# Folding the output projection of an attention layer into its values, and moving halves, maxima and a layer norm

## The chip, the cores and the metric

The kernel runs on all 8 cores of one Trainium2 chip. Each core works on its own 4 of the 32 sequences of the input (256 tokens of 128 channels each); nothing passes between cores. The metric is the device time of the slowest core in microseconds.

## The reference

Six residual updates follow one another on `x` (32 x 256 x 128, fp32). In order: a gated feed-forward layer ("ffn"), a one-head attention ("attn0"), ffn again, a ternary layer ("tern"), a 16-head attention ("attn1", 64 wide per head), and tern again:

```python
x = x + 0.5 * ffn0(layernorm(x))
x = x + attn0(layernorm(x))
x = x + 0.5 * ffn0(layernorm(x))
x = x + 0.5 * (layernorm(x) @ (ternary(weight) * alpha).T + bias)
x = x + attn1(layernorm(x))
x = x + 0.5 * (layernorm(x) @ (ternary(weight) * alpha).T + bias)

# attn1, per sequence and head: q, k, v = x @ W_qkv + b;  k = k + pos_enc
out = softmax(q @ k.T / 8) @ v      # 256 x 256 scores, 64 wide
out = out.reshape(256, 1024) @ W_out + b_out
# attn0: one head over 128 channels; its result is read as 128 x 256 (swapped axes,
# reshaped) before @ w_proj.T + b_proj
```

## The kernel before, in words

Each core holds its 4 sequences ("batches") in SBUF as `x`, 128 partitions x 2 tokens x 128 channels per batch. The kernel has two parts.

**The start.** Four chains, one per batch, each run five layers: ffn, attn0, ffn, tern and "split", which normalises `x` for attn1 and cuts it into a high part `x_hi` (fp32r, TensorE's fast kind of fp32) and a rest `x_lo`. A layer norm is statistics (L379) and moments on VectorE (DVE), the reciprocal deviation `rstd` on POOL (L389, L391), the scaling on DVE (L396) and a turn on TensorE (PE). In attn0, ScalarE (ACT) takes the exponentials, PE turns the probabilities, multiplies them with the values (L562), ACT divides by the sums (L600), PE projects (L570) and DVE adds to `x` (L621). In tern, normalised and turned tokens are multiplied with the ternary weights (L647) and added (L666).

**The loop.** attn1 is 32 pairs of heads, 8 pairs per batch, software-pipelined over each other. For pair n:

- keys and queries: three products of 128x256 each (L1061 to L1063), high and low parts; the sum of keys, bias and position code goes to `k_sum` by DVE (L1335). ACT cuts off the high half of keys (L1256) and queries (L1264), DVE the rest of queries (L1322), POOL the rest of keys (L1351), each in two pieces of 64 partitions, written straight into `qk_parts`, which has a buffer for each of the 8 pairs of a batch. A pair of DMAs (L1381, on SP's queue) copies each high half to the other 64 partitions.
- maxima: `row_max`, two products per head (L1079), into PSUM bank 2, which both heads of a pair share; DVE reduces them (L1283) into `nm1`; PE turns the four columns (L1085), ACT copies them (L1244), and two DMAs (L1388) put them as rows into `q_rest`, so that the scores come out with the maximum taken off.
- scores: four products of 128x256 per head (L1100, L1101); exponentials on ACT (L1218); `weigh`, four fp32 products per head of the exponentials with 96 columns (L1116): 64 of values and 32 of ones, which give the sums. DVE takes reciprocals (L1272) and multiplies (L1275).
- "misc" work between: values (L1163 to L1165, 4 parts of three 512-column products per batch), turns of the outputs (L1172, four per two pairs, with an ACT copy, L1235), the product with `W_out` (L1122, 16 of 128x128 per batch, 64 in all), the update of `x`, and the last tern layer (L1191, L1311) with the store (L1395).

A planner in the kernel (a list scheduler with a table of durations and ranks, `STARTS` to `PART_US`) fixes the order of the instructions of every engine when the program is built. Where its plan leaves PE a gap in the start, `keep_warm` puts products of the unit matrix (L1034, 57 of them); 25 more stand ahead of the last tern layer (L1186).

## Time and profile before

| | us |
|---|---|
| runs of the kernel before | 243.93, 244.3, 248.45 (median 244.3) |
| the profiled execution's own time | 244.05 |
| its span, first to last instruction, slowest core | 241.4 |
| outside the span | 2.65 |
| PE busy | 228.9 (95% of the span) |
| DVE, ACT, POOL busy | 160.4, 151.2, 89.4 |

The profile names the cause of each idle stretch and follows back the chain of work that ended last: 87% of it are PE's own instructions. "Busy" of PE counts the overlap of pipelined products once only, the trace shows each plain fp32 product as two instructions (so the four products of one head's weighing as x8; turns and fp32r products as one each), and an instruction shown with 0.27 us of duration follows the one before it after much less; what one costs is read from the distance of two starts.

### The profile page before, as it was taken

What the parts mean: (1) busy time and instruction counts of PE and PEld (TensorE: products, weight loads), DVE (VectorE), ACT (ScalarE), POOL (GpSimd) and SP (SyncE); (2) the same over time, 40 slices, a digit from 0 to 9 for tenths busy, and PEclk for the clock granted to TensorE, in tenths of its full rate; (3) what the DMA queues carried; (4) which work ended last, traced back from release to release, by engine and by line L of the source; (5) the groups of instructions that cost most, each with busy time, mean ns of one, the idle gap of its engine ahead of it and who ended that gap; (6) DMA issues with size and microseconds to landing.
All of it is one profiled execution on the core that took longest, in us unless ns stands there. A gap on an engine that the chain in (4) does not pass through costs nothing.

```text
span 241.4 us, 6841 instructions; the slowest of 8 cores (239.9 to 241.4 us)
## 1 busy us (share of the span) xinstructions
PE 228.9 (95%) x1798; PEld 216.0 (89%) x1798; DVE 160.4 (66%) x429; ACT 151.2 (63%) x354; POOL 89.4 (37%) x143
## 2 busy tenths in 40 slices
PE   6899999898899999999999999999999999999983
PEld 6688798778789999999999999999999999999972
DVE  4667478679998875869757766665876666654131
ACT  5355782589885778686657787763887786334200
POOL 3474247646765322345323323322333322220002
PEclk9799999999999999999999999999999999999999
DMA  4871000013221312111320222221032321100000
GB/s 123 185 231 46 1 3 1 1 46 87 58 57 40 74 44 51 44 47 44 72 63 18 65 53 68 70 68 44 5 87 48 90 67 44 47 2 0 25 0 22
DMA packets 13771, 12.91 MB, mean 53 GB/s; under 512 B 1646, under 2 KB 13608, under 8 KB 13608
## 3 DMA queue, kind: packets, MB, share of 16 engines
q1 hardware_dynamic: 13588, 12.42, 20.9%
q8 instruction: 16, 0.26, 0.4%
q14 instruction: 19, 0.16, 0.2%
q10 hardware_dynamic: 148, 0.07, 0.1%
HBM read 3.49 MB, written 0.52 MB: 17 GB/s over the span
## 4 chain that ended last, share of the span: by engine, by line
PE 87%; issue 4%; ACT 3%; POOL 2%; DVE 2%; POOLq 0%; DVEq 0%; ACTq 0%
PE bank L1116 24%; PE bank L1100 7%; PE bank L1101 6%; PE bank L1079 6%; PE bank L1122 6%; PE bank L1172 3%; PE bank L1061 3%; PE bank L1062 3%; PE bank L1063 3%; PE bank L1034 2%; PE bank L409 2%; PE bank L457 2%; PE bank L451 2%; PE bank L458 2%; PE bank L463 2%
## 5 line engine op out<-in xcount | busy, mean ns | idle before, releaser
L1351 POOL TENSOR_TENSOR qk_parts<-k_sum,qk_parts 64x256 fp32r<-64x256 f32 x64 | 46.7, 730 | 72.8 <-ACT qk_parts L1256 67.6
L1116 PE MATMUL bank<-v,p 128*128 128x96 f32 x512 | 64.7, 274 | 0.1
L1116 PEld LDWEIGHTS bank<-v,p 128*128 128x128 f32 x512 | 61.5, 191 | 1.7 <-issue 0.9
L1283 DVE TENSOR_REDUCE nm<-bank 128x2 f32<-128x512 f32 x64 | 44.0, 688 | 24.5 <-PE bank L1079 24.0
L1218 ACT ACTIVATE p<-bank 128x512 f32<-128x512 f32 x64 | 35.8, 595 | 19.3 <-PE bank L1101 18.4
L1100 PE MATMUL bank<-qk_parts 128*128 128x256 f32 x128 | 34.4, 298 | 0.1
L1264 ACT ACTIVATE qk_parts<-bank,bqkv 64x256 fp32r<-64x256 f32 x64 | 30.0, 469 | 5.1 <-PE bank L1063 2.9
L1101 PE MATMUL bank<-qk_parts 128*128 128x256 f32 x128 | 32.3, 281 | 0.0
L1322 DVE SCALAR_TENSOR_TENSOR qk_parts<-bank,bqkv,qk_parts 64x256 fp32r<-64x256 f32 x64 | 30.6, 479 | 1.7 <-ACT qk_parts L1264 0.6
L1079 PE MATMUL bank<-qk_parts 128*128 128x256 f32 x128 | 28.9, 307 | 0.1
L1256 ACT CAST qk_parts<-k_sum 64x256 fp32r<-64x256 f32 x64 | 25.9, 404 | 2.6 <-DVE k_sum L1335 1.1
L389 POOL TENSOR_SCALAR var_eps<-moments 128x2 f32<-128x2 f32 x24 | 5.6, 232 | 55.1 <-DVE moments L384 54.6
L1100 PEld LDWEIGHTS bank<-qk_parts 128*128 128x128 f32 x128 | 24.2, 189 | 1.4 <-issue 0.5
L1101 PEld LDWEIGHTS bank<-qk_parts 128*128 128x128 f32 x128 | 24.3, 190 | 0.2
L1079 PEld LDWEIGHTS bank<-qk_parts 128*128 128x128 f32 x128 | 20.0, 190 | 1.0 <-issue 0.4
L396 DVE TENSOR_SCALAR xn<-x,moments,rstd 128x128 f32<-128x128 f32 x48 | 16.4, 383 | 6.4 <-POOL rstd L391 6.2
L1061 PE MATMUL bank<-x_hi,wqk_hi 128*128 128x256 f32 x64 | 19.2, 300 | 0.4 <-DVE k_sum L1335 0.4
L1335 DVE SCALAR_TENSOR_TENSOR k_sum<-bank,bqkv,pos 128x256 f32<-128x256 f32 x32 | 15.4, 480 | 5.9 <-PE bank L1063 5.6
L391 POOL TENSOR_TENSOR rstd<-var_eps,minus_half 128x2 f32<-128x2 f32 x24 | 17.0, 710 | 3.6
L1062 PE MATMUL bank<-x_lo,wqk_hi 128*128 128x256 f32 x64 | 18.0, 281 | 0.0
L1063 PE MATMUL bank<-x_hi,wqk_lo 128*128 128x256 f32 x64 | 17.9, 280 | 0.0
L1244 ACT CAST m_rows<-bank 4x128 fp32r<-4x128 f32 x32 | 8.1, 254 | 15.3 <-PE bank L1085 14.7
(137 smaller groups left out, 416.7 us busy)
## 6 DMA issues: line engine op xcount, KB each, us to landing
qk_parts<-qk_parts SPq DMA_DIRECT2D x64, 128.0 KB, 2.5
outputs<-in_L_attn_W_qkv SPq DMA_DIRECT2D x1, 1536.0 KB, 12.7
qk_parts<-m_rows SPq DMA_DIRECT2D x64, 1.0 KB
wout<-in_L_attn_W_out SPq DMA_DIRECT2D x1, 512.0 KB
out<-x SPq DMA_DIRECT2D x4, 128.0 KB, 1.9
x<-in_x SPq DMA_DIRECT2D x1, 384.0 KB, 5.3
w_raw<-in_L_attn_w_qkv SPq DMA_DIRECT2D x1, 192.0 KB, 4.4
x<-in_x SPq DMA_DIRECT2D x1, 128.0 KB, 2.1
```

The costliest lines, as they stand in the source:

```text
L1061: eng.matmul(out, wqk_hi[:, z, cols], x_hi[:, t.b, :], start=True, stop=False)
L1062: eng.matmul(out, wqk_hi[:, z, cols], x_lo[:, t.b, :], start=False, stop=False)
L1079: mm = eng.matmul(halves(MAX_BANK, S)[:, j, :], q_twice[:, par, t.pr, j * P:(j + 1) * P], k_parts[:, par, t.pr, :], start=True, stop=True)
L1100: eng.matmul(out, k_parts[:, par, t.pr, keys], q_twice[:, par, t.pr, :], start=True, stop=False)
L1101: mm = eng.matmul(out, k_ones[:, par, t.pr, keys], q_rest[:, par, t.pr, :], start=False, stop=True)
L1116: mm = eng.matmul(o_pair()[:, par, j, :], p1[:, t.slot, par, c, j * P:(j + 1) * P], v1[:, c, 2 * t.pr + par, :], start=(c == 0), stop=(c = ...
L1218: eng.activation(p1[:, t.slot, par, :, :], halves(S_BANK[par], S), ACT.Exp, scale=ATTN1_SCALE).then_inc(q["exp_ready"], 1)
L1256: eng.copy(k_ones[r, par, t.pr, :], k_sum[r, t.slot, :]).then_inc(q["k_hi_ready"], 1)
L1264: eng.activation(q_twice[r, par, t.pr, :], banks[Q_BANK][r, 0:S], ACT.Identity, bias=bqk[r, 0, t.pr:t.pr + 1]).then_inc(q["q_hi_ready"], 1)
L1283: eng.tensor_reduce(nm1[:, t.slot, par * J:(par + 1) * J], halves(MAX_BANK, S), AX_X, ALU.max, negate=True).then_inc(q["max_ready"], 1)
L1322: eng.scalar_tensor_tensor(out=q_rest[r, par, t.pr, :], in0=banks[Q_BANK][r, 0:S], scalar=bqk[r, 0, t.pr:t.pr + 1], in1=q_twice[r, par, t. ...
L1351: eng.tensor_tensor(k_parts[r, par, t.pr, :], k_sum[r, t.slot, :], k_ones[r, par, t.pr, :].bitcast(F32), ALU.subtract).then_inc(q["k_lo_re ...
```

## The change

1. **Folded projection.** In the start, the values' weights are multiplied with `W_out` head by head (`vo_turn`, `vo_pe`: 8 turns and 16 products of 64 rows; 4 ACT copies and 4 DVE subtractions split the result into `wvo_hi` and `wvo_lo`). A head's values are then 128 wide and its weighed sum is already its part of the output. `VW` goes from 96 to 129 (one column of ones), the values come in 8 parts per batch where there were 4, and the turns of the outputs, their copies and the products with `W_out` go. Each head's result is divided and added to `x`: even heads by DVE (a reciprocal and two multiply-adds of 128x128), odd heads by ACT (two scaled copies) and POOL (an add into `odd_sum`), the last pair of a batch by DVE. From pair 9 on, odd heads have PSUM bank 7 of their own.
2. **Halves.** Each high half and rest is one 128x256 instruction into `halves_of`, in natural layout; then SP's queue carries two "cross" DMAs (128 KB each, 1 KB runs) and two "place" DMAs (256 KB each, 4 KB runs) per pair. `qk_parts` has 4 slots where it had 8 buffers; a slot is refilled once the scores of four pairs before have been computed.
3. **Maxima.** The reduction writes columns of `nm1` in fp32r, of which two products with the unit matrix (66x128) make rows 64 and 0 of bank 2; ACT copies each row (1x256) into `q_rest`. No DMA.
4. **attn0.** The probabilities are not turned. Their product with `w_proj` divided by the sums (`mix`: DVE makes `share`, a reciprocal and a 128x128 scaling per half) is then multiplied with the values; divide and project go.
5. **tern.** The tokens are turned unnormalised, beside the statistics; the mean is taken off in the ternary weights (centred in the start), and `rstd` is applied in the update (two multiply-adds). The bias of attn1 moves into `odd_sum`.
6. **Plan.** The planner's numbers change and it plans four times. Its gaps get no warming products any more (57 before, 0 now); those ahead of the last tern layer stay.

PE, a stretch of the loop: where the second maxima (L1079, here L1211), the weighing, the turn of the maxima (L1085, here L1220) and the misc work stand. Before:

```order
L1116 MATMUL bank<-v,p 128x96 x4
L1079 MATMUL bank<-qk_parts 128x256 x2
L1116 MATMUL bank<-v,p 128x96 x4
L1172 MATMUL bank<-ident,outputs 128x128 x4
L1100 MATMUL bank<-qk_parts 128x256
L1101 MATMUL bank<-qk_parts 128x256
L1100 MATMUL bank<-qk_parts 128x256
L1101 MATMUL bank<-qk_parts 128x256
L1085 MATMUL bank<-ident,nm 4x128
```

And of the change:

```order
L1211 MATMUL bank<-qk_parts 128x256 x2
L1193 MATMUL bank<-x_hi,wqk_hi 128x256
L1194 MATMUL bank<-x_lo,wqk_hi 128x256
L1195 MATMUL bank<-x_hi,wqk_lo 128x256
L1235 MATMUL bank<-qk_parts 128x256
L1236 MATMUL bank<-qk_parts 128x256
L1235 MATMUL bank<-qk_parts 128x256
L1236 MATMUL bank<-qk_parts 128x256
L1257 MATMUL bank<-v,w_raw 128x129 x4
L1220 MATMUL bank<-ident_r,nm 66x128 x2
```

Between the second maxima and the turn there now stand the queries, one head's scores and one weighing (`w_raw` is the storage of the exponentials); the misc work of turns is gone.

DVE, two reductions of maxima and what stands between them, before:

```order
L1283 TENSOR_REDUCE nm<-bank 128x2
L1272 RECIPROCAL rden<-bank 128x4
L1275 TENSOR_TENSOR outputs<-bank,rden 128x2x2x64
L1283 TENSOR_REDUCE nm<-bank 128x2
L1335 SCALAR_TENSOR_TENSOR k_sum<-bank,bqkv,pos 128x256
L1322 SCALAR_TENSOR_TENSOR qk_parts<-bank,bqkv,qk_parts 64x256 x2
```

And of the change:

```order
L1411 TENSOR_REDUCE nm<-bank 128x2
L1431 SCALAR_TENSOR_TENSOR k_sum<-bank,bqkv,pos 128x256
L1419 SCALAR_TENSOR_TENSOR halves_of<-bank,bqkv,halves_of 128x256
L1392 RECIPROCAL rden<-bank 128x2
L1411 TENSOR_REDUCE nm<-bank 128x2
L1392 RECIPROCAL rden<-bank 128x2
L1398 SCALAR_TENSOR_TENSOR x<-bank,rden,x 128x128 x2
```

The sum, one rest of 128x256 (two of 64x256 before) and a reciprocal now stand ahead of the second reduction of a pair.

PE at the end of the program, before:

```order
L1116 MATMUL bank<-v,p 128x96 x8
L1122 MATMUL bank<-wout,outputs 128x128 x6
L1172 MATMUL bank<-ident,outputs 128x128 x4
L1122 MATMUL bank<-wout,outputs 128x128 x4
L1186 MATMUL bank<-ident 128x128 x25
L409 MATMUL bank<-ident,xn 128x128 x2
L1191 MATMUL bank<-wT,xT 128x128 x2
```

And of the change:

```order
L1257 MATMUL bank<-v,w_raw 128x129 x8
L1290 MATMUL bank<-ident 128x128 x25
L1293 MATMUL bank<-ident,x 128x128 x2
L1298 MATMUL bank<-wT,xT 128x128 x2
```

After the last weighing, only the unnormalised turn and the ternary product are left to PE.

The core of the diff:

```diff
-G = 2
+G = 4
-VW = 96
+VW = C + 1
-WARM_GAP, WARM_SHARE = 0.109, 0.409
+WARM_GAP, WARM_SHARE = 0.649, 0.043
+SLOTS = 4
+M_ROWS = 66
+M_ROW = (64, 0)
+APART_FROM = 9
...
+        def vo_pe(i):
+            def run(pe):
+                half, par = divmod(i, 2)
+                r = slice(par * D, (par + 1) * D)
...
+                for k in range(HALF_PAIRS):
+                    mm = pe.matmul(banks[VO_BANK][:, k * P:(k + 1) * P], wvT[r, half * HALF_PAIRS + k, :],
+                                   wout[r, half * HALF_PAIRS + k, :], start=True, stop=True)
...
-                elif step == "turn probs":
+                elif step == "mix":
...
+                        eng.wait_ge(q["share_ready"], J * s + j + 1)
                         for c in range(J):
-                            mm = eng.transpose(halves(A, S)[:, c, j * P:(j + 1) * P],
-                                               prob[:, s, j * S + c * P:j * S + (c + 1) * P], ident[:, :])
+                            mm = eng.matmul(halves(A, S)[:, c, j * P:(j + 1) * P],
+                                            prob[:, s, j * S + c * P:j * S + (c + 1) * P],
+                                            shares[:, s, j * C:(j + 1) * C], start=True, stop=True)
...
-                elif step == "project":
-                    eng.wait_ge(q["o_copied"], J * (s + 1))
...
+        def tern_update(dve, q, s, y):
+            dve.wait_ge(q["y_ready"], s + 1)
+            dve.wait_ge(q["rstd"], s + 1)
+            dve.wait_ge(q["bias_added"], s + 1)
+            for j in range(J):
+                dve.scalar_tensor_tensor(out=x[:, s, j, :], in0=y[:, j, :], scalar=rstd[:, s, j:j + 1],
+                                         in1=x[:, s, j, :], op0=ALU.mult, op1=ALU.add).then_inc(q["updated"], 1)
...
             def turn_maxima(t):
                 eng.wait_ge(q["max_ready"], 2 * (t.n + 1))
-                eng.transpose(banks[MAX_BANK][0:2 * J, 0:P], nm1[:, t.slot, :], ident[:, :]).then_inc(q["mT_ready"], 1)
+                for j in range(J):
+                    mm = eng.matmul(banks[MAX_BANK][0:M_ROWS, j * P:(j + 1) * P], nm1[:, t.slot, j, :], ident_r[:, :],
+                                    start=True, stop=True)
+                mm.then_inc(q["mT_ready"], 1)
...
-                    eng.wait_ge(m_placed[t.slot], 32 * (t.n // 2 + 1))
+                eng.wait_ge(q["mT_copied"], 2 * t.n + par + 1)
...
-                    eng.copy(m_rows[:, t.slot, :], banks[MAX_BANK][0:2 * J, 0:P]).then_inc(q["mT_copied"], 1)
+                    wait(eng, q["scores_ready"], 2 * (t.n - SLOTS + 1))
+                    for par, row in enumerate(M_ROW):
+                        eng.copy(q_rest[row:row + 1, par, t.at, :],
+                                 banks[MAX_BANK][row:row + 1, 0:S]).then_inc(q["mT_copied"], 1)
...
+                eng.reciprocal(rden1[:, t.slot, par, :], o_head(t, par)[:, :, C]).then_inc(q["rden_ready"], 1)
...
+                for j in range(J):
+                    eng.scalar_tensor_tensor(out=x[:, t.b, j, :], in0=o_head(t, par)[:, j, 0:C],
+                                             scalar=rden1[:, t.slot, par, j:j + 1], in1=x[:, t.b, j, :],
+                                             op0=ALU.mult, op1=ALU.add).then_inc(q["x_added"], 1)
...
+                    for par in range(2):
+                        r = HALF[par]
+                        eng.dma_start(qk_parts[r, par, t.at].rearrange("p i c -> p (i c)").bitcast(F32),
+                                      halves_of[r, t.at].rearrange("p i c -> p (i c)").bitcast(F32)).then_inc(placed[t.at], 16)
```

## Rows read from the trace of the kernel before

**Rows 1.** The head of the page: span, and busy time of each engine.

```profile
span 241.4 us, 6841 instructions; the slowest of 8 cores (239.9 to 241.4 us)
PE 228.9 (95%) x1798; PEld 216.0 (89%) x1798; DVE 160.4 (66%) x429; ACT 151.2 (63%) x354; POOL 89.4 (37%) x143
```

**Rows 2.** Windows: length, busy PE PEld DVE ACT POOL, clock, DMA share, GB/s.

```profile
0.00:10.00 10.00, 6.64 (x30) 5.61 (x31) 5.24 (x20) 4.38 (x6) 2.89 (x14) 0.93 0.57 140
10.00:20.00 10.00, 9.95 (x63) 8.77 (x62) 6.45 (x25) 5.01 (x14) 6.80 (x9) 0.90 0.74 205
120.00:160.00 40.00, 40.00 (x336) 38.99 (x335) 27.57 (x62) 29.11 (x64) 12.27 (x19) 1.00 0.24 58
```

**Rows 3.** Timeline of PE in the loop: start, duration, instruction, count.

```profile
122.94 1.03 PE L1116 MATMUL bank<-v,p 128*128 128x96 f32 x8
123.80 0.27 PE L1085 MATMUL bank<-ident,nm 128*4 128x128 f32 x1
...
125.05 1.95 PE L1122 MATMUL bank<-wout,outputs 128*128 128x128 f32 x16
126.75 0.48 PE L1079 MATMUL bank<-qk_parts 128*128 128x256 f32 x2
...
129.79 0.60 PE L1172 MATMUL bank<-ident,outputs 128*128 128x128 f32 x4
130.15 0.48 PE L1079 MATMUL bank<-qk_parts 128*128 128x256 f32 x2
...
133.26 0.40 PE L1163 MATMUL bank<-wv_hi,x_hi 128*128 128x512 f32 x1
133.50 0.40 PE L1164 MATMUL bank<-wv_lo,x_hi 128*128 128x512 f32 x1
```

**Rows 4.** Groups of PE by line: count, busy us, mean ns, idle before.

```profile
L1122 PE MATMUL bank<-wout,outputs 128*128 128x128 f32 x128 | 16.4, 276 | 1.2 <-ACT outputs L1235 1.2
L1172 PE MATMUL bank<-ident,outputs 128*128 128x128 f32 x64 | 9.6, 273 | 0.0
```

**Rows 5.** Line L1085: count, shortest/mean/longest ns, first and last start.

```profile
L1085 PE MATMUL bank<-ident,nm x32: 269/272/273, 59.7 to 221.8; 128*4 128x128 f32 x32
```

**Rows 6.** Timeline: maxima on DVE and ACT; two ACT copies; bracket: idle, releaser.

```profile
124.22 0.26 ACT L1244 CAST m_rows<-bank 4x128 fp32r<-4x128 f32 x1 [0.28 <-PE bank L1085]
127.41 0.69 DVE L1283 TENSOR_REDUCE nm<-bank 128x2 f32<-128x512 f32 x1 [0.91 <-PE bank L1079]
...
42.38 0.37 ACT L583 COPY work<-bank 128x256 f32<-128x256 f32 x1 [1.62 <-PE bank L539]
42.65 0.38 ACT L586 COPY work<-bank 128x256 f32<-128x256 f32 x1
```

**Rows 7.** Group of the rest of queries on DVE.

```profile
L1322 DVE SCALAR_TENSOR_TENSOR qk_parts<-bank,bqkv,qk_parts 64x256 fp32r<-64x256 f32 x64 | 30.6, 479 | 1.7 <-ACT qk_parts L1264 0.6
```

**Rows 8.** DMA issues: count, size of each, median us to landing.

```profile
qk_parts<-qk_parts SPq DMA_DIRECT2D x64, 128.0 KB, 2.5
```

**Rows 9.** Timeline of the start, first chain: attn0, tern, the loop's first product.

```profile
25.33 0.63 ACT L600 ACTIVATE work<-bank,rden 128x128 f32<-128x128 f32 x2 [0.57 <-PE bank L562]
26.10 0.68 PE L570 MATMUL bank<-wT,work 128*128 128x128 f32 x4 [0.43 <-ACT work L600]
...
36.17 0.49 DVE L379 BATCH_NORM_STATS2 stats<-x 128x6 f32<-128x128 f32 x2
38.39 0.60 DVE L396 TENSOR_SCALAR xn<-x,moments,rstd 128x128 f32<-128x128 f32 x2 [0.42 <-POOL rstd L391]
41.48 0.42 DVE L666 TENSOR_TENSOR x<-x,bank 128x256 f32<-128x256 f32 x1 [0.20 <-PE bank L647]
...
47.28 0.37 PE L1061 MATMUL bank<-x_hi,wqk_hi 128*128 128x256 f32 x1
```

**Rows 10.** Timeline of the end: the last weighing and the last store.

```profile
227.72 1.92 PE L1116 MATMUL bank<-v,p 128*128 128x96 f32 x16
239.29 0.34 SPq L1395 DMA_DIRECT2D out<-x  x1
```

More of the change, by code:

```diff
@@ L772, in misc_before @@
             return None
-        def last_normed(t):
-            if PAIRS - 1 in (last_output(t, 0) or ()):
-                return NB - 1
-            use = misc_use(t, 0)
-            return use[2] if use and use[:2] == ("output", OUT_LAST) else None
-        STAGE = {"keys": 0, "queries": 0, "sums": 0, "split keys": 0, "split queries": 0, "rest of keys": 0,
-                 "rest of queries": 1, "place again": 1, "maxima 0": 3, "maxima 1": 3, "turn maxima": 3,
-                 "turned maxima": 3, "place maxima": 3, "scores 0": 5, "scores 1": 5, "exp 0": 5, "exp 1": 5,
-                 "weigh even": 5, "weigh odd": 6, "norm": 6}
@@ L786, in macaron_kernel @@
[L786 to L792 removed]
+        STAGE = dict(zip(("keys", "queries", "sums", "split keys", "split queries", "rest of keys",
+                          "rest of queries", "cross", "place", "maxima 0", "maxima 1", "turn maxima", "turned maxima",
+                          "scores 0", "scores 1", "exp 0", "exp 1", "weigh even",
+                          "weigh odd", "even", "odd", "divide odd", "add odd"), STAGES))
@@ new lines, in macaron_kernel @@
+        PART_US = {("pe", "maxima"): 0.236, ("pe", "weigh"): 0.9, ("pe", "scores"): 0.475, ("pe", "keys"): 0.354,
+                   ("pe", "queries"): 0.354, ("pe", "turn"): 0.13,
+                   ("act", "exp"): 0.59, ("act", "turned"): 0.8, ("act", "split"): 0.45, ("act", "misc"): 0.59,
+                   ("dve", "rest"): 0.48, ("dve", "maxima"): 0.69, ("dve", "even"): 0.9, ("dve", "odd"): 0.15, ("act", "divide"): 0.6, ("pool", "add"): 0.75,
+                   ("dve", "finish"): 0.91, ("dve", "sums"): 0.48,
+                   ("dve", "tern"): 0.7,
+                   ("pool", "rest"): 0.75, ("pool", "deviation"): 1.05, ("pool", "bias"): 0.75, ("sp", "place"): 1.3, ("sp", "cross"): 1.36,
@@ L841, in misc_ready @@
         def misc_ready(engine, t, place):
-            use, last = misc_use(t, place), last_output(t, place)
-            if use is None:
-                if engine == "dve":
-                    return misc_done("pe", ("last", PAIRS - 1, NB - 1))
-                return max(misc_done("act", ("turn", last[-1] // 2, NB - 1)),
-                           done("dve", "rest of queries", NB * PAIRS - 1), done("dve", "sums", NB * PAIRS - 1))
-            what, part, b = use
+            what, part, b = misc_use(t, place)
@@ L927, in macaron_kernel @@
-        ATTN0_W, TERN_W, SPLITS, BIASES, ZEROS = range(NB, NB + 5)
+                free_at = odd_done(n - 1) if apart(t) else done("dve", "even", n)
+                if n == APART_FROM:
+                    free_at = max(free_at, *(layer_end(s, END) + HOPS["dve"] for s in range(NB)))
+                return max(done("act", "exp 1", n), free_at)
+            if name == "even":
+                return done("pe", "weigh even", n)
+            if name == "odd" and on_dve(t, 1):
+                return max(done("pe", "weigh odd", n), done("pool", "add odd", n - 1))
@@ L934, in macaron_kernel @@
-                 ("pool", "rest of keys"), ("pool", "deviation", "bias"),
-                 ("sp", "place again"), ("sp", "place maxima"), ("sp", "store")]
-        LOOP = NB + 5
+                 ("dve", "rest of queries"), ("dve", "maxima 0", "maxima 1"), ("dve", "even", "odd"),
+                 ("dve", "misc 0", "finish"), ("dve", "sums"),
+                 ("pool", "rest of keys"), ("pool", "add odd"), ("pool", "bias", "deviation"),
+                 ("sp", "cross"), ("sp", "place"), ("sp", "store")]
@@ L937, in macaron_kernel @@
+        LOOP = NB + 7
         CHAINS = LOOP + len(PARTS)
@@ L1021, in macaron_kernel @@
+        best, first = None, order
+        for _ in range(PLANS):
+            end, starts = latest(plan(first))
+            if best is None or end < best[0]:
+                best = end, {name: list(steps) for name, steps in chain_steps.items()}
+            first = lambda s, starts=starts: starts[s, place[s]]
+        chain_steps.update(best[1])
         warm = {}
         at, seen = 0.0, False
-        for k, (begin, s, layer, step) in enumerate(chain_steps["pe"]):
+        for k, (begin, s, layer, step, us) in enumerate(chain_steps["pe"]):
```

874 lines of the change are left out of this document (458 added, 416 removed).

## The prediction

> **What bounds the kernel now.** I read the page's busy shares first [rows 1]: TensorE (PE) works 95% of the span, the next engine (VectorE, DVE) 66%. A share is only a mean, so the windows come next: over 40 us in the middle of the loop PE is busy for all 40.00, at a granted clock of 1.00, while DVE has 27.57, ACT 29.11 and POOL 12.27 [rows 2]. There is no wait to remove there; in the loop only the number and price of PE's products count, so long as no other ring becomes longer. The first 20 us differ: clock 0.93 and 0.90, DMA share up to 0.74 [rows 2]. The timeline of the first chain shows the loop's first product at 47.28 [rows 9], and the timeline of the end 9.65 us from the end of the last weighing (227.72 + 1.92 = 229.64) to the store at 239.29, with hardly any product in it [rows 10]. So there are three stages with three limits: latency, PE, latency. The sum is made against the profiled execution, 244.05 us, which is 0.25 below the median of the runs (244.3); of it 2.65 lie outside the span.
>
> **Loop: products removed.** A duration in the trace includes overlap, so I price by the distance of starts. Sixteen L1122 take 126.75 - 125.05 = 1.70, 0.106 each; four L1172 take 0.36, 0.09 each [rows 3]. There are 128 and 64 of them [rows 4]: 13.6 + 5.8 = 19.4. Of this about 1.2 lie in the tail (eight late outputs and a turn) and are counted there: **-18.2**. Where PE is never idle, all of it is on the path.
>
> **Loop: products added.** Values: four more parts in each of four batches, three 512-column products each, at 133.50 - 133.26 = 0.24 [rows 3]: 16 x 3 x 0.24 = **+11.5**. The turn of the maxima is two fp32r products of 128 columns instead of one turn; no row shows that form. By columns of the 512-column row it is next to nothing more, 0; by whole fp32 products (two instructions of 0.107 each [rows 3]) 32 x (2 x 0.214 - 0.09) = 10.8. I take one instruction of 0.1 for the second, 32 x 0.1 = **+3.2**: fp32r rows are nearest, and their columns alone are too few to count.
>
> **Loop: weighing at 129 columns.** 64 heads' weighings of 0.86 each [rows 3] go from 96 to 129 columns. The bounds are 0 and a price by columns, 64 x 0.86 x 33/96 = +18.9. I take **0**: in rows 3, 96 columns (0.107) and 128 columns (0.106) of the same type have the same distance, so the columns are not what these products wait for. The Trainium skill ("TensorE: Matmul & The Clock Gate", section "Back-to-back issue gap") gives the gap of an isolated product as growing with its columns; by that the sum would be 18.9 higher. The rows at 96 and 128 columns don't agree with it here, though no row shows 129.
>
> **Loop: the maxima ring.** Both heads share bank 2, so a pair is a ring: maxima 0, reduction, maxima 1, reduction, turn, copies, next maxima 0. Its rows: a reduction begins 0.66 after its products (127.41 against 126.75) and lasts 0.69; the copy of the turned rows begins 0.42 after the turn (124.22 against 123.80) [rows 6]. Two ACT copies, as there now are, take 42.65 + 0.38 - 42.38 = 0.65 [rows 6], against 0.26 for the one copy of before. Bare, that is 2 x (0.66 + 0.69 + 0.15) + 0.42 + 0.65 + 0.15 = 4.2 us. PE's own work per pair is about 4.8 (18 products of 256 columns for keys, queries, maxima and scores at 0.12, half of the 0.24 for 512; two weighings 1.72; a value part 0.72; the turn 0.2). But the order now puts a sum, a rest and a reciprocal (0.48 [rows 7], 0.48, 0.2) ahead of the second reduction of a pair, and after laying one period out by hand the ring closes at 4.9 to 5.0. I charge 0.1 us for each of 31 pairs, **+3.1**; the bounds are 0 (the planner's order fits) and 0.25 each, 7.8.
>
> **Loop: what goes beside it.** DVE loses one rest per pair (64 instructions of 0.48 become 32 [rows 7]) and the multiplication, and gains two multiply-adds and a reciprocal; ACT loses two splits and the turns' copies and gains two scaled copies, a row copy and more value copies. Both keep a third of the window free [rows 2], so 0, but they shift by some tenths, which is in the ring's 0.1. POOL loses 32 rests and gains an add: 0. **DMAs**: per pair SP issues four of 768 KB together instead of two of 256 KB. In the window 58 GB/s took a share of 0.24 [rows 2]; 512 KB more per 5 us are some 100 GB/s more, a share of about 0.65. A transfer of 128 KB lands in 2.5 [rows 8]; the place DMAs of 256 KB may take 5, or twice that beside others. Slots come free four pairs ahead, some 20 us, so 0, with **+1** for slower SBUF accesses beside the traffic (my guess; bounds 0 and 3). The DMA of the maxima goes: nothing waited for it where PE was full.
>
> **Start.** In tern, the first chain loses everything between statistics and update but the deviation: before 41.90 - 36.17 = 5.73 [rows 9]; now statistics to deviation 38.39 - 36.17 = 2.2 and an update of 0.6: **-2.9**. In attn0, divide and project go (26.78 - 25.33 = 1.45 [rows 9]) and the second share comes in (0.7): **-0.8**. Of this 3.7 the loop sees less: PE is busy for 9.95 of 10 us from 10 to 20 [rows 2], largely with the other chains, and what of theirs isn't done when the loop starts is done in it. I keep some 40%, **-1.5** (bounds 0 and -3.7). The `vo` work (8 turns and 16 fp32 products, 8 x 0.09 + 32 x 0.107 = 4.1) lies where PE waits for chains, in the place of the 57 warming products that go: 0; without cover +4.1.
>
> **The clock at the start.** At 0.90 to 0.93 [rows 2] the clock falls to its lower level (1.2 of 2.4 GHz) for a part of it even with the warming products. Without them, the stages up to 47 us could run lower. About 14 product steps like L570's 0.68 [rows 9], a good third of it pipeline, stand on the first chain's path, some 0.45 of clocked work each; at half the clock this is +6. Bounds 0 and 6; **+1**, as other chains fill most gaps (9.95 of 10 busy from 10 to 20 [rows 2]). The Trainium skill (same page, "What's actually happening") says the throttled state is the default and that activity lifts it; by that alone the removal speaks for the 6. The trace has the clock back at 1.00 in the middle.
>
> **Drain and tail.** From the last turn (221.8 [rows 5]) to the end of the last weighing 7.84 passed, with six late outputs (12 x 0.106 = 1.3, counted above) between. Now the row copies, four score products, exponentials and weighings of both heads remain, about 4.5 by the rows of the ring: **-2**. From there to the store, 9.65 before. Now: reciprocal and two multiply-adds (0.9 with a hop), statistics to deviation 2.2 [rows 9], an update of 0.6 and 0.4 to the store, 4.1; the turn and product of tern run beside the statistics: **-5.5**.
>
> **Sum.** -18.2 + 11.5 + 3.2 + 0 + 3.1 + 1 - 1.5 + 1 - 2 - 5.5 = -7.4: **236.6 us**, about 3% faster. The likeliest one's own range is 232 to 241.
>
> **Rivals.**
>
> *Everything fits.* No stall of the ring (-3.1), no contention (-1), no clock loss (-1), the start's gain reaches the loop's end (-2.2): 229.3. For it: the bare ring of 4.2 is below PE's 4.8. Against: DVE's queue in the order.
>
> *A cold start.* +5 more for the clock and 0.25 instead of 0.1 of stall (+4.7): 246.3. For it: the 57 products are gone and the clock was below 1 with them. Against: PE was nearly full from 10 us on.
>
> *The ring decides (slower).* If in each pair a reduction stands one more operation of 0.48 late, because ACT's rows, the divisions and the splits come in bursts, a period is 5.4 instead of 4.9: +0.48 x 31 = 14.9, 251.5. For it: rows 6 show 0.66 between products and reduction already, and one bank for both heads. Against: the ring of 4.2 has 0.6 spare; it decides slower (over 249) from 0.4 us per pair beyond my 0.1.
>
> *Weighing by columns (slower).* +18.9: 255.5, by the price above; it decides from 12.6 in all, 0.2 per head. The rows speak against it.
>
> *The slots run dry.* If place DMAs, queued on SP behind crosses that wait, land over 9 us late, four slots don't cover it, and each microsecond that PE then stands per pair is 31: 267 for one. Against: 20 us of lead.
>
> **How the numbers follow.** Chances: forecast 0.47, everything fits 0.20, cold start 0.15, ring 0.08, columns 0.04, slots 0.03, and 0.03 for something unseen on the good side (under 227.5). A measurement of this kernel tells about 2% from no change: faster is under 239.4, slower over 249.2. Of the forecast's 0.47 some 0.10 lie between 239.4 and 241. Faster: 0.37 + 0.20 + 0.03 = 0.60; same: 0.10 + 0.15 = 0.25; slower: 0.08 + 0.04 + 0.03 = 0.15. The range leaves out the ring, the columns, the slots and the lowest, 0.18: 227.5 to 247.
>
> **What would show it.** The weighing's instructions (L1257) 0.107 apart; the first key product near 45 (47.28 before); PE without idle of over 0.3 ahead of L1211; turns 4.9 to 5.0 apart; the last weighing's end to the store 4.1. I am wrong if PE waits for `nm` or the row copies for more than 0.3 per pair, if the clock of the first 45 us is under 0.8, or if L1211 waits for a place DMA.

## The result, and the profile after

The changed kernel takes 243.74 us (median of 20 runs, 241.99 to 258.67), the kernel before 245.25 on the same chips; the ratio is 0.9934 with a 95% interval of 0.991 to 0.9958. The ratio leaves out runs in which some cores show a clearly lower clock, such as the one of 258.67 (0.87 on two cores). The kernel is faster, but by 0.7% and not by the 3% that I had forecast: of some 7 us, less than 2 came. Its profiled execution took 243.22 us, with a span of 241.7, against 244.05 and 241.4 of before. The head of its page (as [rows 1]):

```profile
span 241.7 us, 6725 instructions; the slowest of 8 cores (238.5 to 241.7 us)
PE 224.7 (93%) x1653; PEld 207.3 (86%) x1653; DVE 154.4 (64%) x478; ACT 148.9 (62%) x376; POOL 81.4 (34%) x136
```

Two things stand in the first line. The span of the slowest core has not moved, and the cores lie 3.2 us apart, where they lay 1.5 apart [rows 1]. Most cores did gain: the medians of the two dies are 239.5 and 239.7 after, 240.7 and 241.3 before. The time is that of the slowest.

So what fell lies outside the span: 2.65 us before and 1.52 after in the profiled executions. Over the executions that the ratios use, the slowest core's span has a median of 242.2 after and of 242.1 to 242.3 before, and what lies outside has 1.6 against 2.3 to 2.4. The forecast had taken this part as unchanged. Why it fell stays open; the kernel before without its warming products, below, shows the same (1.7).

Where the cores part is shown by the keys' first product of the loop (L1193) and the turns (L1220) on the slowest core, 1, and on the fastest, 4. The line of a source lists count, shortest/median/longest ns, first and last start. Core 1:

```profile
L1193 PE MATMUL bank<-x_hi,wqk_hi x64: 277/283/474, 59.7 to 216.0; 128*128 128x256 f32 x64
L1220 PE MATMUL bank<-ident_r,nm x64: 222/228/306, 71.0 to 228.6; 128*66 128x128 f32 x64
```

Core 4:

```profile
L1193 PE MATMUL bank<-x_hi,wqk_hi x64: 277/282/470, 56.5 to 212.8; 128*128 128x256 f32 x64
L1220 PE MATMUL bank<-ident_r,nm x64: 221/228/306, 67.9 to 225.4; 128*66 128x128 f32 x64
```

From the first key product to the last turn, the stretch called the loop's length from here on, both need 168.9 us, to a tenth; they differ by 3.2 before that. Before, the same points stood at 47.28 and 221.8 [rows 5, 9], 174.5 apart. So the span divides into three parts: the last turn comes 3.6 us later on a good core and 6.8 on the slowest; from there to the end of the last weighing it is 4.75 after and 7.9 before; from there to the end of the span 8.3 after and 11.8 before.

The groups of PE by line, as [rows 4]:

```profile
L1257 PE MATMUL bank<-v,w_raw 128*128 128x129 f32 x512 | 68.5, 278 | 1.8 <-ACT w_raw L1331 0.6 <-DVE x L1398 0.5 <-ACT o_odd L1351 0.4
L1220 PE MATMUL bank<-ident_r,nm 128*66 128x128 f32 x64 | 11.4, 260 | 0.0
L391 PE MATMUL bank<-wout,v 64*128 64x128 f32 x32 | 4.6, 285 | 0.0
L370 PE MATMUL bank<-ident,w_raw 128*128 128x128 f32 x8 | 1.2, 275 | 0.0
```

L391 and L370 are the folding of the weights. Summing for every PE instruction the time to the next start (at most its own duration) gives PE's work without overlap. Before it is 228.9, of which 7.5 are the 57 warming products, so 221.3 of use. After it is 221.2 on core 4 and 224.7 on core 1. **PE's useful work did not shrink at all**: outputs and turns -20.7, values +11.3, the turn of the maxima +4.2, the folding +5.35 (4.34 + 1.01), weighing -1.3, and small ones. Within the loop's length it fell by 6.2, from 172.2 to 166.0, and the length by 5.6. But of the chains' products 7.2 us that had stood there now stand ahead of the loop; attn1's own products in it rose by 1.3. So the loop's 5.6 were moved into the start and not saved.

Windows of the start, as [rows 2], cores 4, 5 and 1:

```profile
10.00:20.00 10.00, 7.88 (x55) 7.03 (x54) 7.19 (x29) 4.60 (x14) 6.38 (x12) 1.00 0.72 219
...
10.00:20.00 10.00, 7.52 (x32) 6.12 (x31) 6.75 (x26) 2.91 (x9) 6.35 (x12) 0.67 0.69 209
...
10.00:20.00 10.00, 8.19 (x35) 7.04 (x34) 5.20 (x24) 3.09 (x9) 5.02 (x10) 0.84 0.89 185
```

On core 5 PE was granted its lower level (1.2 of 2.4 GHz) for much of these 10 us (0.67 in the mean) and got 32 instructions done where core 4 did 55; core 1, the slowest, got 35 (0.84 in the mean). The four cores that read 0.67 to 0.84 here have their first key product at 58.0 to 59.7, the four that read 1.00 at 56.5 to 57.2.

The end, timeline of the slowest core, as [rows 10] (start, duration, instruction, in brackets the idle time before and what ended it):

```profile
231.30 2.02 PE L1257 MATMUL bank<-v,w_raw 128*128 128x129 f32 x16 [0.56 <-ACT w_raw L1331]
...
235.40 0.37 DVE L454 BATCH_NORM_AGGREGATE moments<-stats 128x2 f32<-128x6 f32 x2
...
236.48 0.72 POOL L471 TENSOR_TENSOR x<-x,btern_b 128x256 f32<-128x256 f32 x1 [5.35 <-PE bank L1293]
...
237.42 0.22 POOL L459 TENSOR_SCALAR var_eps<-moments 128x2 f32<-128x2 f32 x1 [0.22 <-POOL x L471]
238.08 0.71 POOL L461 TENSOR_TENSOR rstd<-var_eps,minus_half 128x2 f32<-128x2 f32 x1 [0.44 <-POOL var_eps L459]
238.96 0.61 DVE L706 SCALAR_TENSOR_TENSOR x<-bank,rstd,x 128x128 f32<-128x128 f32 x2 [3.19 <-POOL rstd L461]
```

The moments end at 235.77, but POOL begins on them at 237.42: the bias stands ahead in its queue and waits for the turn of `x` (L1293).

### The profile page after: what moved, and what is told of

Same layout as the page of the kernel before. It is cut to its first block, busy times and chain, and to the rows that moved or that the text cites. A ratio compares the mean times of both kernels' runs of the same rounds, so it can differ in the third digit from the quotient of the medians.

```text
span 241.7 us, 6725 instructions; the slowest of 8 cores (238.5 to 241.7 us)
## 1 busy us (share of the span) xinstructions
PE 224.7 (93%) x1653; PEld 207.3 (86%) x1653; DVE 154.4 (64%) x478; ACT 148.9 (62%) x376; POOL 81.4 (34%) x136
## 4 chain that ended last, share of the span: by engine, by line
PE 82%; issue 5%; ACT 4%; DMA 3%; DVE 3%; SPq 1%; POOL 1%; DVEq 0%; ACTq 0%; POOLq 0%
PE bank L1257 24%; PE bank L1211 7%; PE bank L1235 7%; PE bank L1236 6%; PE bank L1283 3%; PE bank L1284 3%; PE bank L1193 3%; PE bank L1285 3%; PE bank L1194 3%; PE bank L1195 3%; DMA w_raw<-in_L_ffn_W_v 2%; PE bank L520 2%; PE bank L614 2%; DMA qk_parts<-halves_of 2%; PE bank L478 2%
## 5 line engine op out<-in xcount | busy, mean ns | idle before, releaser
L1257 PE MATMUL bank<-v,w_raw 128*128 128x129 f32 x512 | 68.5, 278 | 1.8 <-ACT w_raw L1331 0.6
L1411 DVE TENSOR_REDUCE nm<-bank 128x2 fp32r<-128x512 f32 x64 | 44.1, 690 | 33.5 <-PE bank L1211 33.0
L1257 PEld LDWEIGHTS bank<-v,w_raw 128*128 128x128 f32 x512 | 62.1, 191 | 3.8 <-issue 3.1
L1331 ACT ACTIVATE w_raw<-bank 128x512 f32<-128x512 f32 x64 | 37.7, 596 | 9.6 <-PE bank L1236 9.6
L1461 POOL TENSOR_TENSOR odd_sum<-o_odd,odd_sum 128x256 f32<-128x256 f32 x24 | 17.4, 727 | 55.6 <-ACT o_odd L1351 55.6
L1443 POOL TENSOR_TENSOR halves_of<-k_sum,halves_of 128x256 fp32r<-128x256 f32 x32 | 23.5, 734 | 36.8 <-ACT halves_of L1370 36.5
L1359 ACT CAST qk_parts<-bank 1x256 fp32r<-1x256 f32 x64 | 23.2, 362 | 13.2 <-PE bank L1220 12.2
L1211 PE MATMUL bank<-qk_parts 128*128 128x256 f32 x128 | 27.7, 298 | 1.5 <-ACT qk_parts L1359 1.1
L1398 DVE SCALAR_TENSOR_TENSOR x<-bank,rden,x 128x128 f32<-128x128 f32 x72 | 22.0, 347 | 6.2 <-DVE rden L1392 6.0
L1211 PEld LDWEIGHTS bank<-qk_parts 128*128 128x128 f32 x128 | 19.7, 189 | 5.8 <-issue 5.1
L1340 ACT COPY v<-bank 128x512 f32<-128x512 f32 x32 | 18.6, 582 | 6.0 <-PE bank L1285 5.8
L1193 PE MATMUL bank<-x_hi,wqk_hi 128*128 128x256 f32 x64 | 20.3, 318 | 0.4 <-DVE x_lo L775 0.4
L1351 ACT ACTIVATE o_odd<-bank,rden 128x128 f32<-128x128 f32 x56 | 17.1, 355 | 2.8 <-DVE rden L1392 2.8
```

What stands on the lines that cost most here:

```text
L1193: eng.matmul(out, wqk_hi[:, z, cols], x_hi[:, t.b, :], start=True, stop=False)
L1211: mm = eng.matmul(halves(MAX_BANK, S)[:, j, :], q_twice[:, par, t.at, j * P:(j + 1) * P], k_parts[:, par, t.at, :], start=True, stop=True)
L1257: mm = eng.matmul(o_head(t, par)[:, j, :], p1[:, t.slot, par, c, j * P:(j + 1) * P], v1[:, c, 2 * t.pr + par, :], start=(c == 0), stop=(c ...
L1331: eng.activation(p1[:, t.slot, par, :, :], halves(S_BANK[par], S), ACT.Exp, scale=ATTN1_SCALE).then_inc(q["exp_ready"], 1)
L1359: eng.copy(q_rest[row:row + 1, par, t.at, :], banks[MAX_BANK][row:row + 1, 0:S]).then_inc(q["mT_copied"], 1)
L1398: eng.scalar_tensor_tensor(out=x[:, t.b, j, :], in0=o_head(t, par)[:, j, 0:C], scalar=rden1[:, t.slot, par, j:j + 1], in1=x[:, t.b, j, :], ...
```

## The experiments

After the result I held three theories. **Start**: the folding is not hidden, and the slowest core loses some 3 us by the clock between 10 and 20 us. **Loop**: it is bound by PE's work still, or (rival) by the ring of the maxima. **Tail**: POOL's queue.

### Warming products back in the start

```diff
-WARM_GAP, WARM_SHARE = 0.649, 0.043
+WARM_GAP, WARM_SHARE = 0.109, 0.409
```

> The changed kernel with the planner's two numbers for warming products as before (WARM_GAP, WARM_SHARE = 0.109, 0.409): 31 products of the unit matrix go back into the gaps of the start. Theory A (the start loses some 3 us on the slowest core because the granted clock falls between 10 and 20 us, which the warming products prevented): the clock of that stretch back to 0.9 to 1.0 on all cores, the loop's first key product at 56.5 to 57 on every core instead of 56.5 to 59.7, and 241 to 242 us, 2 to 3 less. Theory B (the clock follows from the late start, not from missing products, and products only fill PE): the clock stays where it is, time unchanged or up to 2 us longer.

243.97 us, ratio 0.9964 (0.9924 to 1.0004): not better than the change. Spans by core:

```profile
core 0: 238.3 us, clock 0.999
core 1: 238.8 us, clock 0.997
core 2: 242.9 us, clock 0.991
core 3: 238.3 us, clock 0.994
```

Theory A holds for the clock, which reads 1.00 on all eight cores from 10 to 20 us, and for seven cores, which have lost their delay (238.3 to 239.4, first key product at 56.2 to 57.3). It misses the time, because core 2 has its first key product at 60.9. On core 2 the one long wait of PE from 18 to 60 us, and the load of `W_qkv` with its time from issue to landing, are:

```profile
PE bank L526 <- ACT work L541: 2.7, 1, 2.7
```

```profile
w_raw<-in_L_attn_W_qkv SPq DMA_DIRECT2D x1, 1536.0 KB, 16.5
```

It is issued at 8.7 on every core, so it landed at 25.2 here, and at 22.2 on core 0 (13.5). ACT's queue holds the splitting of these weights ahead of a step of the chains (L541), and the plan reckons with 22 (`LOADED`). After PE's wait of 2.7 the granted clock of this core was at its lower level from 27.1 to 30.5, and the 16 products of L430 took 3.35 us where they take 1.95 on cores 0, 1 and 3. So a second cause can make a core slow: a late load. In the changed kernel's own profile it was not the cause: the load landed at 24.6 on core 1, but ACT came to the splitting at 25.2, and on no core did it wait for the load for over 0.4. That profile's spread goes with the clock.

### The folding of the weights twice

```diff
-                for k in range(HALF_PAIRS):
+                for k in [*range(HALF_PAIRS)] * 2:
                     mm = pe.matmul(banks[VO_BANK]...
```

and the same for its turns.

> The changed kernel with the 16 products and 8 turns that fold W_out into the values' weights issued twice, 4.3 + 1.0 = 5.3 us more of PE's work in the start, at the same places of the order. Theory A (PE's own work sets the end, also in the start, so this work was never hidden): +4 to +5.5 us, about 248. Theory B (as I had predicted: it lies where PE waits for the chains): 0 to +1.

247.18 us, ratio 1.0074 (1.0025 to 1.0123): 3.4 above the change; the dies' medians are 244.5 and 244.4, 4.9 above those of the change. On core 3, whose clock was whole:

```profile
L1193 PE MATMUL bank<-x_hi,wqk_hi x64: 278/283/476, 61.2 to 217.8; 128*128 128x256 f32 x64
```

61.2 against 56.5 of the change's core 4: 4.7 us, for 4.3 of work by the distances of starts (9.7 where it was 5.35); the loop is 169.2 long, as before. Theory A: a second folding delays the loop by its whole work. That the first one cost as much is inferred from this; a kernel without it was not run.

### Less product work in the loop

```diff
-                    eng.matmul(out, lo, wvo_hi[...], start=False, stop=True).then_inc(q["v_ready"], 1)
```

The product before it becomes the last of its group.

> The changed kernel without the third product of each value part (the low half of x times the high half of the weights is left out of the values): 32 products of 512 columns less, 32 x 0.232 = 7.4 us of PE's work. Theory A (PE's own work sets the period of the loop): -6 to -7.5 us, 236 to 238. Theory B (the ring of the maxima, one PSUM bank and DVE's queue, sets the period): -1 to -3, and PE's idle time in the loop grows by 4 us or more.

242.67 us, ratio 0.9882 (0.9823 to 0.9942): 1.3 below the change by the two ratios, whose intervals overlap. The loop shows it clearly. On core 6:

```profile
L1193 PE MATMUL bank<-x_hi,wqk_hi x64: 277/284/468, 57.2 to 211.6; 128*128 128x256 f32 x64
L1220 PE MATMUL bank<-ident_r,nm x64: 222/228/306, 68.5 to 224.2; 128*66 128x128 f32 x64
```

From the first key product to the last turn 167.0 instead of 168.9: 7.4 us of work left out, 1.9 gained. Theory B: in the changed kernel less work of PE no longer makes the loop that much shorter. PE's busy time hardly shows it, 39.09 of 40 us from 120 to 160 on core 1 in the change and 38.84 on core 1 here. The idle time ahead of the maxima (L1211) does, here on core 1:

```profile
  issue: 10.4, 23
```

In the change this row reads 5.1 us in 17 waits (shown further below). It is the idle time of the loader of PE's weights ahead of these products; 5.3 of the 7.4 us show there. Ring and PE are nearly level: in the change PE's work still fills 166.0 of the loop's 168.9 us.

### The kernel before without its warming products

```diff
-WARM_GAP, WARM_SHARE = 0.109, 0.409
+WARM_GAP, WARM_SHARE = 0.109, 0.0
```

> The kernel before without the 57 warming products (WARM_SHARE 0). Theory A (they kept the clock up): the clock between 10 and 20 us falls to 0.65 to 0.85 on most cores and the time rises by 2 to 3 us, to 247. Theory B (they only fill gaps): the time stays within 1 us.

243.63 us, ratio 0.9956 (0.9926 to 0.9985): 1.1 less, near theory B and not the rise of A. In the profiled execution the cores spread, 238.9 to 243.1 (239.9 to 241.4 with them): the loop's first key product lies between 45.3 and 49.4, with them between 45.9 and 47.4. But that execution is the longest of the ten. Over all ten the fastest core's span has a median of 238.9 (240.0 with them) and the slowest's one of 242.0 (242.3 with them). So the products cost the best cores 1 us, and that they spare the slowest is not shown.

### Reckoning with a late load, warming products, a shorter tail

```diff
-FIRST_WEIGHTS, LOADED = 7.4, (8.0, 9.0, 22.0, 18.5, 8.0, 20.0, 5.8)
+FIRST_WEIGHTS, LOADED = 7.4, (8.0, 9.0, 26.0, 18.5, 8.0, 20.0, 5.8)
-WARM_GAP, WARM_SHARE = 0.649, 0.043
+WARM_GAP, WARM_SHARE = 0.109, 0.409
-WARM_UP, KEEP_WARM = 16, 25
+WARM_UP, KEEP_WARM = 16, 16
-                 ("pool", "rest of keys"), ("pool", "add odd"), ("pool", "bias", "deviation"),
+                 ("pool", "rest of keys"), ("pool", "add odd"), ("pool", "deviation", "bias"),
```

> The changed kernel with four numbers or places changed: the plan reckons with W_qkv landing at 26 us instead of 22 (LOADED), the warming products of before are back in the start, the last tern layer's deviation stands ahead of its bias on POOL, and 16 instead of 25 warming products stand ahead of the last turn. Theory A (the slowest core is the one on which W_qkv lands after 24 us or the clock falls, so that the first key product of the loop comes up to 4 us later than on the others; and in the tail the reciprocal deviation waits behind the bias): the first key products of all cores within 1.5 us of each other near 56, the time from the last weighing to the end 1.2 to 2 us shorter than the 8.3 of the changed kernel, 238 to 240 us in all. Theory B (the spread of the cores is the chip's, whatever the plan): spread still 3 to 4 us, 241.5 to 243.

240.24 us, ratio 0.9821 (0.9757 to 0.9884) against the change's 0.9934, so 2.8 us below it. The spans are 237.2 to 238.8; the first key products 53.2 to 54.7, also on core 1, where `W_qkv` landed at 26.4 (17.6 after its issue):

```profile
L1193 PE MATMUL bank<-x_hi,wqk_hi x64: 277/283/471, 53.5 to 212.4; 128*128 128x256 f32 x64
```

Theory A holds for the start. The tail gave 0.6 instead of 1.2 to 2 (7.7 against 8.3): now the bias comes last on POOL and the update waits for that. The loop from first key product to last turn is 171.4, 2.5 longer than in the change, since it starts 3 us earlier and more of the other chains' work falls into it (PE's work in it is 169.1 instead of 166.0).

### Twice the row copies

```diff
                     for par, row in enumerate(M_ROW):
+                        eng.copy(row_again[row:row + 1, par, :], banks[MAX_BANK][row:row + 1, 0:S])
                         eng.copy(q_rest[row:row + 1, par, t.at, :], ...
```

> The changed kernel with each ACT copy of a row of maxima issued twice (first into a spare row), two more copies of 0.36 per pair between the turn and the next maxima. Theory A (the ring of the maxima sets the loop's period of 5.08): 0.4 to 0.7 us per pair, the loop from the first key product to the last turn 12 to 22 us longer than 168.9. Theory B (the ring has the 0.6 us of slack that I had given it, something else sets the period): 0 to 4 us longer.

259.11 us. Of core 6 the loop's ends, and what the idle time ahead of the maxima (here L1212) ended in (us, times); "issue" is again that of the weight loader, the other row PE's own:

```profile
L1194 PE MATMUL bank<-x_hi,wqk_hi x64: 277/283/468, 59.8 to 230.6; 128*128 128x256 f32 x64
L1221 PE MATMUL bank<-ident_r,nm x64: 218/228/306, 71.2 to 244.2; 128*66 128x128 f32 x64
...
  issue: 20.8, 33
  ACT qk_parts L1363: 10.8, 26
```

And the same of the change (L1211):

```profile
  issue: 5.1, 17
  ACT qk_parts L1359: 1.1, 2
```

184.3 us from first key product to last turn (244.2 - 59.8 = 184.4 by the rounded rows), 15.4 more, 0.50 for each of 31 pairs. What the copies add is less than two times 0.36, since they overlap. A pair's copies here, and in the change on core 4, where the next maxima follow:

```profile
150.56 0.36 ACT L1361 CAST row_again<-bank 1x256 fp32r<-1x256 f32 x1 [0.74 <-PE bank L1221]
...
151.49 0.36 ACT L1363 CAST qk_parts<-bank 1x256 fp32r<-1x256 f32 x1
...
150.74 0.75 ACT L1359 CAST qk_parts<-bank 1x256 fp32r<-1x256 f32 x2 [0.41 <-PE bank L1220]
151.66 0.45 PE L1211 MATMUL bank<-qk_parts 128*128 128x256 f32 x2
```

From the first start to the last end it is 1.28 us here and 0.75 in the change (means of 32 pairs): 0.53 more in the ring, 0.50 more in the loop. Here the next maxima begin 0.14 after the last copy in every pair; in the change it is 0.14 to 0.18 in 20 of 31 pairs, and 0.24 in the mean. So the ring had 0.1 us of slack per pair or less, where I had left it 0.6. Theory A; two row copies by ACT are in the ring.

### More DMA traffic, and less

One more 256 KB DMA per pair, waited for like the others:

```diff
+                        if par == 0:
+                            eng.dma_start(again[r, t.at], halves_of[r, t.at]...).then_inc(placed[t.at], 16)
```

> The changed kernel with one more DMA of 256 KB per pair (the same halves of even heads into a spare place), 1024 KB instead of 768 KB per pair, waited for like the others. Theory A (the DMAs have their four slots of time and cost nothing): the loop within 0.5 us of 168.9, DMA share of the loop from 0.65 to about 0.85. Theory B (transfers are late, or their traffic slows the engines): the loop 3 us or more longer and maxima waiting for the place DMAs.

Windows of core 0 from 80 to 200 us:

```profile
80.00:120.00 40.00, 39.15 (x309) 37.13 (x307) 27.93 (x80) 29.90 (x75) 14.80 (x23) 1.00 1.02 214
120.00:200.00 80.00, 78.24 (x621) 73.44 (x620) 51.40 (x145) 54.24 (x135) 23.33 (x34) 1.00 0.92 204
```

The time is 249.15 us, ratio 1.0178 (1.009 to 1.0265). The DMA engines are full, and the loop is 173.6 to 176.8 us long, 5 to 8 more: theory B for this traffic. PE's idle time behind place DMAs ahead of the maxima is 3.9 us on core 6, in 3 waits; in the change it is 0.3, once. And one place DMA fewer from the fifth pair on:

```diff
-                    for par in range(2):
+                    for par in range(2 if t.n < SLOTS else 1):
```

> The changed kernel in which from the fifth pair on only the even heads' halves are placed by DMA (odd heads go on with the halves of earlier pairs, so their results are left out): 512 KB per pair instead of 768. Theory A (at a DMA share of 0.65 the transfers cost the loop nothing): the loop within 0.5 us of 168.9. Theory B (late landings or contention already cost something in the changed kernel): 1.5 to 5 us shorter.

243.46 us, ratio 0.9969 (0.9948 to 0.999). On core 0:

```profile
120.00:200.00 80.00, 79.23 (x635) 74.91 (x634) 52.11 (x148) 55.63 (x139) 23.75 (x35) 1.00 0.48 108
```

The loop is 168.9 long, as in the change: theory A. At the change's share of 0.60 to 0.67, 256 KB per pair less gain the loop nothing; 256 KB more cost it 5 us and over.

### Twice the rest of the queries on DVE

```diff
+                    eng.scalar_tensor_tensor(out=rest_again[:, :], in0=banks[Q_BANK][:, 0:S], ...
                     eng.scalar_tensor_tensor(out=q_lo[:, t.at], in0=banks[Q_BANK][:, 0:S],
```

> The changed kernel with DVE's rest of the queries computed twice (first into a spare buffer), 0.48 us more per pair in DVE's queue, ahead of a reduction of maxima. Theory A (DVE's queue is part of the ring that sets the period): the loop 8 to 15 us longer. Theory B (DVE has slack between the reductions): 0 to 3 us longer.

245.66 us, ratio 1.0028 (0.9991 to 1.0066). The loop is 171.0 long, 2.1 more, for 32 x 0.48 = 15.4 us of DVE work: theory B. What stands ahead of a reduction in DVE's queue is mostly covered.

### The late load alone

Only the change of `LOADED` above.

> The changed kernel with one number changed, the time at which the plan reckons with W_qkv (22 to 26 us). Against the kernel with that number, warming products and the shorter tail, it lacks the last two. Theory A (late loads make the slow cores, the clock the rest): first key products within 3 us of each other, none over 57, 241 to 242 us. Theory B (the clock makes the slow cores and warming products are what helped): first key products spread by 3 to 4 us as in the changed kernel, 242.5 to 243.5.

242.94 us, ratio 0.993 (0.9899 to 0.9962): no better than the change. First key products from 53.0 to 55.2, none late; the loads landed at 21.6 to 23.5 here. It is between the theories: the spread shrank, as A said, but on four cores the clock fell in the start and their first key products are the late ones (53.6 to 55.2, the others 53.0 to 53.8), and the time is B's. Alone, neither this number nor the warming products shorten the time; the kernel with both (and the shorter tail) did.

### The last bias on DVE

As the kernel of 240.24, with POOL's order as in the change, but the last batch's bias on DVE:

```diff
+                    if t.b == NB:
+                        eng.wait_ge(t_f["t_ready"], t.b)
+                        eng.wait_ge(t_f["stats"], J * t.b)
+                        add_bias(eng, t_f, t.b - 1, btern_b)
                     tern_update(eng, t_f, t.b - 1, halves(MISC))
```

> The changed kernel with the plan's 26 us for W_qkv, the warming products, 16 instead of 25 products ahead of the last turn, and the bias of the last batch's tern layer added by DVE, which is idle then, instead of POOL. Theory A (POOL's queue of bias and deviation is what the tail waits for): from the last weighing to the end 6.7 to 7.0 us, against 8.3 of the changed kernel and 7.7 with the deviation first; 239 to 240 us. Theory B (the ternary product or the clock sets the tail): 7.5 or more.

**239.64 us, ratio 0.9799 (0.9759 to 0.9839): 2% faster than the kernel before, and by the two ratios 3.3 us below the change.** Its tail:

```profile
233.51 0.37 DVE L454 BATCH_NORM_AGGREGATE moments<-stats 128x2 f32<-128x6 f32 x2
233.86 0.43 DVE L471 TENSOR_TENSOR x<-x,btern_b 128x256 f32<-128x256 f32 x1
234.03 0.33 POOL L459 TENSOR_SCALAR var_eps<-moments 128x2 f32<-128x2 f32 x1 [4.81 <-DVE moments L454]
234.51 0.71 POOL L461 TENSOR_TENSOR rstd<-var_eps,minus_half 128x2 f32<-128x2 f32 x1
235.39 0.61 DVE L706 SCALAR_TENSOR_TENSOR x<-bank,rstd,x 128x128 f32<-128x128 f32 x2 [1.10 <-POOL rstd L461]
```

POOL begins 0.15 after the moments instead of 1.65, and the last weighing to the end takes 6.9 to 7.1 us on all cores: theory A.

### A row on DVE

One of the two row copies moves to DVE, with a place of its own in the plan, and the table `STAGES` is set anew.

```diff
+                elif name == "turned odd":
+                    eng.wait_ge(q["mT_ready"], t.n + 1)
+                    wait(eng, q["scores_ready"], 2 * (t.n - SLOTS + 1))
+                    row = M_ROW[1]
+                    eng.tensor_copy(q_rest[row:row + 1, 1, t.at, :], banks[MAX_BANK][row:row + 1, 0:S])...
```

> As the kernel with the bias on DVE, and the row of the odd head's maxima is copied by DVE at the same time as ACT copies the even head's; the planner's stages are set anew for it. The two copies of 0.65 in the ring become about 0.4. Theory A (the ring of the maxima sets the loop's period): the loop from first key product to last turn 3 to 7 us shorter than the 171.4 of the same kernel with both copies on ACT; 234 to 237 us. Theory B (DVE's queue is late for its row, or PE's own work is the bound by now): within 2 us of 171.4, or longer.

241.96 us, ratio 0.99 (0.9867 to 0.9934), 2.5 above the kernel that it was made from; the loop is 174.3 to 176.1 long, 3 to 5 more. Of core 1 from 80 to 210 us, PE's waits (total, times, longest):

```profile
PE bank L1258 <- ACT o_odd L1352: 3.0, 2, 1.6
PE bank L1212 <- DVE qk_parts L1422: 0.7, 1, 0.7
```

B's number, but not a clean test: with the new stages the odd heads' divisions come late, and weighing waits for them. Whether the ring gets shorter by this stays open.

## Why the prediction was wrong, step by step

The forecast was 236.6 with a range of 227.5 to 247. The time lies inside the range and the direction came out as forecast; the size was wrong by a factor of over four (3.1% forecast, 0.7% measured). The direction was luck: on the slowest core the last turn missed its forecast by +5.4, the drain by +0.1 and the tail by +2.0, together 7.5 against a gain of 7.4, so that its span did not get shorter. What fell lies outside the span, where I had forecast no change.

- **The folding put at 0 was the step that failed.** "8 turns and 16 fp32 products ... lies where PE waits for chains: 0; without cover +4.1." It is 5.35 us of PE's work, and doing it twice cost another 4.7 to 4.9. A row against it stood in my own list: 9.95 of 10 us busy from 10 to 20 [rows 2]. That part of this was warming products did not make it room. On core 4 the folding runs from 28.4 to 54.5, and PE is busy there for 13.82 of the 15 us from 30 to 45. Argued, and not tested, is the reason: with the chains bound by latency and PE at once, the loop began when its own chain and everything put ahead of it were through.
- **"The clock at the start: +1"**, and nothing for the loads. The last turn came 3.6 later on a good core and 6.8 on the slowest. I had forecast +1.4 for that point (-16.9 of the products removed, since 1.3 of them came after it, +11.5, +3.2, +3.1, +1, -1.5, +1). On the good core, 4, PE's useful work up to that point rose by 7.3: the folding's 5.35, and 1.3 of attn1's own products in the loop, where the terms above give -2.2. PE's other time, idle or warming, fell by 3.6. The other 3.2 are the spread of the cores, which a sum made on one profiled core cannot show. Two rows bear on it: clock 0.93 and 0.90 in the start [rows 2], and the cores' 239.9 to 241.4 [rows 1]. The *cold start* was a rival with 0.15; the lower clock does occur, and in the changed kernel's profile the spread goes with it. But warming products alone did not mend the time, since a late load of `W_qkv` cost some core as much. The kernels with both mended gained 2.8 to 3.3 us together with the shorter tail. From 10 to 20 us all eight cores of the changed kernel with warming products had 1.00, and four of eight without them 0.67 to 0.84; in the kernel before, two cores had 0.88 and 0.90 with them. The Trainium skill ("TensorE: Matmul & The Clock Gate", "What's actually happening") says that the throttled state is the default and activity lifts it. The changed kernel's numbers agree with it; the kernel before without its products reads 1.00 there. How much of the start's -1.5 came cannot be told from these runs.
- **The loop.** For the products removed I had -19.4 in all (-18.2 and the 1.2 of the tail); by the distances of starts it is -20.7. Of it 4.9 lay behind the last turn, where I had 2.5. Values +11.5: +11.3. The second turn product +3.2: +4.2 (the turns of a pair take 0.2 instead of 0.09). Weighing at 129 columns 0: 54.1/512 = 0.106 per instruction, against 0.108 before by the same reckoning, so -1.3, and the rival by columns is out. The Trainium skill's growth with columns (same page, "Back-to-back issue gap") is not seen between 96 and 129 columns here. The 18.9 that the prediction names beside it is the row of 0.86 scaled by columns, not a figure of the page. The +1 for slower accesses beside the DMA traffic was a guess without a row; with a third of that traffic less the loop is as long as before.
- **The ring.** I laid its period at 4.9 to 5.0 and charged 0.1 per pair, 3.1 in all; the measured period is 5.08 (157.5 us over 31 pairs). In this change it cost less: the loop's length without PE's work went from 2.3 to 3.0. But I had left it 0.6 of slack per pair, and it has 0.1 or less. I had added PE's savings and the ring's loss as if they were independent; a further 7.4 us of products gave 1.9, a quarter of their price.
- **Drain** -3.3 with its outputs: -3.1, right. **Tail** -5.5: -3.4 to the store. I had counted statistics to deviation at 2.2, with the bias beside it; it is one queue. POOL stood 1.65 behind the bias, and 25 warming products held the turn until 235.9, 0.8 after `x` was there.
- Of the signs that I had named, the distance of 0.107 held. The turns are 5.08 apart (4.9 to 5.0 forecast). The first key product came at 56.5 to 59.7 instead of near 45, and from the last weighing's end to the store it was 6.3 instead of 4.1. No place DMA held up the loop (0.3 us once).

## What to carry to other kernels

An operation is hidden only if the engine idles where it stands and the work behind it can wait; ask of work put into a full start what it delays, and double it to see. When a change takes work off the bounding engine, work out the next ring's period and cap the gain there, instead of adding gain and loss. In a program on many cores sum against the slowest one, and look at what differs between cores (loads, clock) before trusting a gain in a latency-bound stretch.

## What the runs showed of the hardware

- A load of 1.5 MB, issued at 8.7 us on the eight cores (once at 9.7), landed between 18.9 and 26.4 us after the span's start; which core had it late differed from run to run.
- The DMA engines carried 768 KB per pair at a share of 0.6 to 0.67, and the loop was no shorter with 512 KB; 1024 KB filled them (0.92 to 1.02) and made it 5 to 8 us longer.
- An ACT copy of a single row of 256 elements (0.36 us) takes about as long as one of 128 rows (0.37 [rows 6]), and four in a row take 1.28.
- The clock column of the first 15 us can mislead: in the kernel before without its warming products it reads 1.00 on all cores from 10 to 20 us, but some cores did 46 PE instructions in 9.5 busy us and others 57 in 9.0.
